# Third normalisation: statistics ahead of the last unit's, scaling on ScalarE, other banks; projection weights split in six pieces during the stages

## The chip, the cores and the metric

The kernel runs on one core of one Trainium2 chip. Time is the device time of one execution in microseconds (us), the median of three runs. A core has TensorE (PE, matrix products), VectorE (DVE), ScalarE (ACT), GpSimd (POOL) and SyncE (SP, which here issues the transfers), each with its own queue of instructions, tied by semaphores.

## The reference, cut to what matters

Two transformer layers run over x of 4 batches x 512 tokens x 256 features in float32. Each layer modulates its normalised input by a shift and a scale computed from a condition, and gates what it adds back.

```python
# layer 0: attention with 16 heads of 128, distances as a bias; then a feed-forward of stages
h = layernorm(x) * (1 + ca) + sa
x = x + ga * L0_attention(h)
h = layernorm(x) * (1 + cb) + sb
# L0_ffn: h = (cos(ph) + sin(ph)) * sigmoid(amp); twice: h = LN(h + h@ent_w@ent_pw); h = LN(h + paths)
x = x + gb * L0_ffn(h)
# layer 1: attention with one head of 256; then a gated feed-forward with decoded weights
h = layernorm(x) * (1 + ca1) + sa1                       # the "third normalisation"
qkv = h @ w_qkv.T + b_qkv                                # 256 -> 3 x 256, the "projections"
x = x + ga1 * (softmax(q @ k.T / 16) @ v @ w_out.T + b_out)
h = layernorm(x) * (1 + cb1) + sb1
x = x + gb1 * L1_ffn(h)
```

## The kernel before

The tokens lie in 16 tiles of 128 (four per batch), x in SBUF for the whole kernel. Products in float32 are made of three float16 products: each operand is split into a high part (rounded to float16) and a low part (the difference), and `split3` adds high x high, high x low and low x high. So every operand of a matmul costs an instruction for its high part, usually on ACT, and one for its low part, on DVE or POOL.

The code around the change is one block of the program (lines 1405 to 1905) with a queue written out by hand for each engine. What orders the work is the order of these lines and the semaphores; there is no planner here.

**The stages.** The feed-forward of layer 0 is four stages over four batches, 16 units `u` (stage `u // 4`, batch `u % 4`). PE multiplies (line 1693) into PSUM banks `2b` and `2b + 1`. DVE takes the statistics of a unit (`statistics(u)`, lines 1830 to 1837), POOL the reciprocal root (`rstd`, L1467, a power), ACT writes the high part scaled (`xn_hi`, L1570), DVE the low part of the unit before (`low`, L1844), and SP issues two transposing transfers per unit (L1423) into `fT_hi` and `fT_lo`, which PE reads one stage, that is four units, later. The last stage, units 12 to 15, has no transposes: DVE multiplies by rstd and gate into `xnq` (`gated(u)`, L1852) and adds this to x for batches 0 and 1 (L1857); POOL does so later for batches 2 and 3 (L1476). In units 0 to 7 POOL also adds the gate's bias to two tiles of x each (L1471).

**The third normalisation** is the object `ln2` of the class `LayerNorm`. It works on two batches at a time, `b0 = 0` for batches 0 and 1 and `b0 = 1` for 2 and 3. On DVE `normalise` takes eight `bn_stats` (L278), combines them (`combine_stats`, L349 to L357), then scales and centres x into `xq` with a `tensor_scalar` per tile (L286); POOL makes rstd between (L308). PE transposes xq through the two banks 6 and 7 (`tensor`, L334; batch 1 waits until batch 0 has been read), DVE modulates out of the banks into `tq` (L295), ACT makes `hT_hi` (L324) and POOL `hT_lo` (L316). All of `ln2` for b0 = 0 stands in DVE's queue behind `gated(15)`.

**The projection weights** `wq1` (256 x 768, as 128 x 2 x 768) are loaded by SP after the transposes of unit 3. ACT makes their high parts after the stages' last `xn_hi`, in two pieces, the first scaled by -16 (L1573) and the second by 16 (L1574). DVE makes the low parts behind the modulation (L1881). PE waits for them, for all gated sums and for the parts of a batch (`wait_parts`), and then runs `projections(0)`, `projections(1)`, the transposes of b0 = 1, and the projections of batches 2 and 3. Projection groups go to banks 0 to 5; batch b waits for slots that DVE has freed (`s_plo`; for batch 0 a plain increment behind the weights' low parts).

Of the kernel before, what the change touches and what calls it, by code (L numbers as in the profile page):

```python
# [21 lines left out]
ALU = mybir.AluOpType  # L22
# [4 lines left out]
P = 128  # L27
# [15 lines left out]
WS = 16.0  # L43
# [59 lines left out]
def build(nc, A):  # L103
# [147 lines left out]
    class LayerNorm:  # L251
# [4 lines left out]
        def __init__(self, tag, xq, tq, banks, layer, scale, shift):  # L256
            self.xq, self.tq, self.banks = xq, tq, banks
            self.layer, self.scale, self.shift = layer, scale, shift

            self.stats, self.vareps, self.rstd, self.xn, self.turned, self.tmp, self.hi, self.lo = (  # L260
                k.sem(f"{tag}_{n}") for n in ("stats", "vareps", "rstd", "xn", "turned", "modulated", "hi", "lo"))
# [11 lines left out]

        def normalise(self, v, b0):
            for sl in range(2):
                b = 2 * b0 + sl
                for t in range(TB):
                    v.bn_stats(stats[:, b * TB + t, :], x[:, b * TB + t, :]).then_inc(self.stats, 1)  # L278
                v.wait_ge(self.stats, (TB + 5) * b + TB)
                combine_stats(v, self.stats, b, (TB + 5) * b + TB, EPS).then_inc(self.vareps, 1)  # L280
            for sl in range(2):
                b = 2 * b0 + sl
                v.wait_ge(self.rstd, b + 1)
                v.wait_ge(self.turned, KT * b + KT)
                for t in range(TB):
                    v.tensor_scalar(self.xq[sl][:, t, :], x[:, b * TB + t, :], mean[:, ds(b * TB + t, 1)],  # L286
                                    rstd[:, ds(b * TB + t, 1)], ALU.subtract, ALU.mult).then_inc(self.xn, 1)

        def modulate(self, v, b0):
            for sl in range(2):  # L290
                b = 2 * b0 + sl
                for c in range(KT):
                    v.wait_ge(self.turned, 2 * KT + KT * b + c + 1)
                    v.wait_ge(self.lo, KT * b + c + 1)
                    v.tensor_scalar(self.tq[sl][:, c, :], self.banks[c][:, :],  # L295
                                    modT[:, self.layer, self.scale + c, ds(b, 1)],
                                    modT[:, self.layer, self.shift + c, ds(b, 1)], ALU.mult, ALU.add
                                    ).then_inc(self.tmp, 1)
# [27 lines left out]
        def tensor(self, pe, b0):  # L326
            for sl in range(2):
                b = 2 * b0 + sl
                for c in range(KT):
                    pe.wait_ge(self.tmp, KT * b + c + 1)  # L330
                    for t in range(TB):
                        if c == 0:
                            pe.wait_ge(self.xn, b * TB + t + 1)
                        ins = pe.transpose(self.banks[c][:, t * P:(t + 1) * P],  # L334
                                           self.xq[sl][:, t, c * P:(c + 1) * P], ident[:, :])
# [975 lines left out]
    tq3 = [n3(f"tq3_{i}", [P, KT, S], F32) for i in range(2)]  # L1311
    ln2 = LayerNorm("ln2", xq3, tq3, bank[6:8], 1, CA, SA)
    s_wq1, s_bout, s_gate3, s_whi3, s_wlo3 = (k.sem(n) for n in ("wq1_in", "bout_in", "gate3_in", "w1_hi", "w1_lo"))
# [92 lines left out]
    with nc.Block() as block:  # L1406
# [34 lines left out]
        def _(g):  # L1441
# [21 lines left out]
            for u in range(NU):  # L1463
# [4 lines left out]
                if st < 3:  # L1468
                    for i in range(2 * u, min(2 * u + 2, NT)):
                        xt = x[:, i, :]  # L1470
                        g.tensor_tensor(xt, xt, gate[:, i // TB * D:(i // TB + 1) * D], ALU.add).then_inc(s_xb, 1)  # L1471
            ln2.gpsimd(g, 0)
            for b in (2, 3):
# [7 lines left out]
        def _(act):  # L1481
# [80 lines left out]
            for u in range(3 * B):  # L1562
# [5 lines left out]
                for t in range(TB):  # L1568
                    i = b * TB + t
                    act.activation(xn_hi[u % 2][:, t, :], stage_bank(b, t), ACT.Copy, scale=rstd[:, i:i + 1]  # L1570
                                   ).then_inc(s_xh, 1)
            act.wait_ge(s_wq1, 32)
            act.activation(wq1_hi[:, :, 0:D], wq1[:, :, 0:D], ACT.Copy, scale=-WS).then_inc(s_whi3, 1)  # L1573
            act.activation(wq1_hi[:, :, D:3 * D], wq1[:, :, D:3 * D], ACT.Copy, scale=WS).then_inc(s_whi3, 1)  # L1574
            act.activation(wo1_hi[:], wo1[:], ACT.Copy, scale=WS).then_inc(s_whi3, 1)
            ln2.scalar(act, 0)

# [18 lines left out]
        def _(pe):  # L1596
# [66 lines left out]
            for u in range(NU):  # L1663
# [17 lines left out]
                for t in range(TB):  # L1681
# [10 lines left out]
                    for i, (a, w) in enumerate(terms):  # L1692
                        ins = pe.matmul(stage_bank(b, t), a, w, start=(i == 0), stop=(i == len(terms) - 1))
                    ins.then_inc(s_mm, 1)
            ln2.tensor(pe, 0)

            def projections(b):
                ln2.wait_parts(pe, b)
                for i in range(2 * KT):
                    pe.wait_ge(s_plo, 6 * b + i + 1)  # L1700
                    split3(pe, bank[i][:, :], [((wq1_hi[:, c, i * P:(i + 1) * P], wq1_lo[:, c, i * P:(i + 1) * P]),
                                                (hT_hi[:, c, ds(b * S, S)], hT_lo[:, c, ds(b * S, S)]))
                                               for c in range(KT)]).then_inc(s_pmm, 1)
                for i in range(2):
# [6 lines left out]
                    ins.then_inc(s_pmm, 1)  # L1711
            pe.wait_ge(s_wlo3, 2)
            pe.wait_ge(s_xm, TB * B)
# [7 lines left out]
        def _(v):  # L1721
# [137 lines left out]
            statistics(0)  # L1859
            for u in range(1, NU):  # L1860
                statistics(u)
                if u - 1 < 3 * B:
# [12 lines left out]
            gated(NU - 1)  # L1875
            ln2.free_slots(v)
            ln2.normalise(v, 0)
            ln2.modulate(v, 0)
            for i, (o, w, sg) in enumerate(((0, D, -WS), (D, 2 * D, WS))):
                v.wait_ge(s_whi3, i + 1)  # L1880
                v.scalar_tensor_tensor(wq1_lo[:, :, o:o + w], wq1[:, :, o:o + w], sg, wq1_hi[:, :, o:o + w],  # L1881
                                       ALU.mult, ALU.subtract).then_inc(s_wlo3, 1)

            v.sem_inc(s_plo, 6)
            v.wait_ge(s_whi3, 3)
            v.wait_ge(s_bc3, 3)
# [399 lines left out]
```

## Time and profile before

| | |
|---|---|
| median of 3 runs | 988.42 us (987.18 to 990.62) |
| profiled execution | 989.59 us, of which the span from first to last instruction is 987.8 |
| PE busy | 908.5 us, 92% |
| DVE busy | 751.4 us, 76% |
| ACT busy | 596.6 us, 60% |
| POOL busy | 649.8 us, 66% |
| mean granted PE clock | 0.962 of full |

Busy time is the sum of an engine's instructions; waits, branches and the issuing of transfers are not counted. The rows further down name a line of the kernel, the engine, the operation, what it writes and reads, and in brackets the idle time before it with what ended that. All times inside the execution are counted from its first instruction. In the names, buffer numbers are left out: `wq` is `wq1`, `xq` is `xq3`.

### The profile page before, as it was taken

Reading aid. Unit: us, or ns where it says so; the run is one execution under the profiler, and the core shown is the slowest. Engines: PE = TensorE matmul, PEld = TensorE weight load, DVE = VectorE, ACT = ScalarE, POOL = GpSimd, SP = SyncE. Lnnn points to the kernel's source line nnn. Section 1 sums busy time; section 2 is a strip of 40 time slices with the busy share of each in tenths; the row PEclk is TensorE's granted clock in tenths of the full one; section 3 lists DMA queues with packets and bytes.
Section 4 is the critical chain, followed back from the end, with each engine's and each line's share of the span. In section 5 each row is a group of like instructions: output and inputs, shape, how many; then the busy total and the mean of one; then the engine's idle time right before and its main releaser. Section 6 shows DMA issues by size and latency. Waiting matters only on the chain. (4 is left out here: it accounts for less than half of the span.)

```text
span 987.8 us, 17126 instructions
## 1 busy us (share of the span) xinstructions
PE 908.5 (92%) x5529; PEld 531.3 (54%) x5529; DVE 751.4 (76%) x1799; ACT 596.6 (60%) x1396; POOL 649.8 (66%) x818
## 2 busy tenths in 40 slices
PE   6998999999999999999999985979994979968998
PEld 4654556656555655555555552544552545534555
DVE  6778998898898889888888897654789745584322
ACT  4788778768868777787676882473331444424231
POOL 2668899989999999998898892213524423555321
PEclk9899999999999999999999996989996898989999
DMA  9455556534443334544354462201860000000001
GB/s 340 143 127 139 132 106 143 108 65 81 81 79 76 70 73 80 82 80 76 59 82 80 79 162 57 84 0 33 171 123 1 1 0 1 0 22 0 22 22 42
DMA packets 206664, 77.12 MB, mean 78 GB/s; under 512 B 198724, under 2 KB 198904, under 8 KB 205944
## 3 DMA queue, kind: packets, MB, share of 16 engines
q1 hardware_dynamic: 206584, 76.14, 35.2%
q8 instruction: 40, 0.66, 0.3%
q14 instruction: 40, 0.33, 0.1%
HBM read 25.74 MB, written 2.12 MB: 28 GB/s over the span
## 5 line engine op out<-in xcount | busy, mean ns | idle before, releaser
L767 POOL TENSOR_TENSOR parts<-prob,parts 128x512 f16<-128x512 f32 (+3 forms) x256 | 247.1, 984 | 10.5 <-ACT parts L854 0.3
L761 POOL TENSOR_SCALAR prob<-prob,sinv 128x512 f32<-128x512 f32 (+3 forms) x256 | 154.2, 602 | 65.4 <-DVE sinv L1063 45.0
L863 ACT ACTIVATE prob<-prob,smin 128x512 f32<-128x512 f32 (+3 forms) x256 | 140.5, 550 | 49.1 <-DVE smin L1044 49.0
L854 ACT ACTIVATE parts<-prob 128x512 f16<-128x512 f32 (+3 forms) x256 | 119.9, 468 | 56.3 <-POOL prob L761 49.9
L1044 DVE CUSTOM_DVE_ANT_0 prob<-bank,alibi 128x512 f32<-128x512 f32 (+3 forms) x256 | 110.9, 485 | 15.9 <-PE bank L99 10.7
L1251 PE MATMUL bank<-turned,v_hi 128*128 128x128 f16 (+3 forms) x512 | 104.4, 305 | 6.8 <-DMA turned<-parts 6.5
L99 PE MATMUL bank<-hT_hi,wqk_hi 128*128 128x512 f16 x256 | 98.1, 383 | 0.4 <-DVE hT_lo L535 0.2
L99 PE MATMUL bank<-hT_lo,wqk_hi 128*128 128x512 f16 x256 | 98.0, 383 | 0.0
L99 PE MATMUL bank<-hT_hi,wqk_lo 128*128 128x512 f16 x256 | 98.0, 383 | 0.0
L1014 DVE TENSOR_SCALAR onehot<-idx,entry,lutb 128x1072 f16<-128x1072 f16 x120 | 83.2, 734 | 0.1
L99 PE MATMUL bank<-k_hi,q_hi 128*128 128x512 f16 (+3 forms) x256 | 74.3, 303 | 6.4 <-DVE q_lo L973 6.3
L1236 PE MATMUL bank<-wo_hi,ctx_hi 128*128 128x256 f16 x256 | 70.7, 276 | 8.5 <-DVE ctx_lo L1059 5.4
L973 DVE SCALAR_TENSOR_TENSOR q_lo<-bank,bcol,q_hi 128x512 f16<-128x512 f32 x64 | 47.8, 747 | 39.9 <-ACT q_hi L831 39.5
L1251 PE MATMUL bank<-turned,v_lo 128*128 128x128 f16 (+3 forms) x256 | 78.0, 305 | 0.0
L99 PE MATMUL bank<-k_lo,q_hi 128*128 128x512 f16 (+3 forms) x256 | 77.5, 303 | 0.0
L99 PE MATMUL bank<-k_hi,q_lo 128*128 128x512 f16 (+3 forms) x256 | 74.1, 302 | 0.0
L1236 PE MATMUL bank<-wo_hi,ctx_lo 128*128 128x256 f16 x256 | 70.8, 276 | 0.0
L1236 PE MATMUL bank<-wo_lo,ctx_hi 128*128 128x256 f16 x256 | 70.7, 276 | 0.0
L747 POOL TENSOR_TENSOR alibi<-dist,slopes 128x512 f32<-128x512 f32 x64 | 66.3, 1037 | 0.1
L846 ACT ACTIVATE ctx_hi<-bank,bcol 128x512 f16<-128x512 f32 x64 | 43.4, 679 | 28.1 <-PE bank L1251 27.5
L1251 PEld LDWEIGHTS bank<-turned,v_hi 128*128 128x128 f16 x512 | 46.2, 99 | 23.3 <-DMA turned<-parts 10.5
L2105 POOL TENSOR_TENSOR mT_lo<-prod,mT_hi 128x512 f32 (+3 forms) x24 | 27.6, 1155 | 46.7 <-ACT mT_hi L2126 46.7
(302 smaller groups left out, 2401.9 us busy)
## 6 DMA issues: line engine op xcount, KB each, us to landing
stage<-in_wqk SPq DMA_DIRECT2D x8, 512.0 KB, 4.3
turned<-parts SPq DMA_TRANSPOSE x256, 2.9
idx<-in_idx SPq DMA_DIRECT2D x1, 2144.0 KB, 14.5
stage<-in_wv SPq DMA_DIRECT2D x4, 512.0 KB, 6.0
stage<-in_wo SPq DMA_DIRECT2D x4, 512.0 KB, 4.0
gate<-gate_rows SPq DMA_DIRECT2D x4, 512.0 KB, 4.2
wmod<-in_wmod SPq DMA_DIRECT2D x3, 512.0 KB, 7.7
wmod<-in_wmod SPq DMA_DIRECT2D x1, 1536.0 KB, 7.8
```

The source lines that it names most:

```text
L99: ins = pe.matmul(out, a, b, start=(i == 0), stop=(i == len(terms) - 1), **kw)
L747: g.tensor_tensor(alibi[slot][:], dist[:], slopes[:, ds(head, 1)].broadcast_to([P, S]), ALU.mult).then_inc(s_alibi, 1)
L761: g.tensor_scalar(part, part, sinv[:, t:t + 1], PS, ALU.mult, ALU.mult).then_inc(s_norm, 1)
L767: g.tensor_tensor(prob_part(1, t), prob[:, SOFF[t]:SOFF[t] + (t + 1) * P], prob_part(0, t), ALU.subtract).then_inc(s_plo0, 1)
L846: act.activation(ctx_hi[:], ctx_bank[:, :], ACT.Identity, bias=bcol[:, ds(2 * H + out_h, 1)]).then_inc(s_chi, 1)
L854: act.activation(prob_part(0, t), prob[:, SOFF[t]:SOFF[t] + (t + 1) * P], ACT.Copy).then_inc(s_phi0, 1)
L863: act.activation(part, part, ACT.Exp, bias=smin[:, t:t + 1], scale=-1.0, accum_out=ssum[:, t:t + 1]).then_inc(s_exp, 1)
L973: v.scalar_tensor_tensor(q_lo[:], q_bank[:, :], bcol[:, ds(head, 1)], q_hi[:], ALU.add, ALU.subtract).then_inc(s_qlo, 1)
L1014: v.tensor_scalar(out, idx16[:, r * DCHUNK:(r + 1) * DCHUNK], entry[:, ds(m, 1)], lutb[:, 1 + part, ds(m, 1)], ALU.is_equal, ALU.mult).the ...
L1044: v.tensor_tensor_reduce(prob[:, SOFF[t]:SOFF[t] + w], score_out[t], alibi[r % 2][:, S - w:S], 1.0 / (WS * WS), 3e38, ALU.add, ALU.min, sm ...
L1236: ins = pe.matmul(oa[t // 2][:, (t % 2) * D:(t % 2 + 1) * D], ch[:, t * P:(t + 1) * P], wh[:, out_h, :], start=(out_first and t % 2 == 0 a ...
L1251: ins = pe.matmul(ctx_bank[:, j * P:512], vp[:, slot, j, col:col + HD], turned_part(part, j), start=(j == 3 and i == 0), stop=(j == 0 and ...
```

## The change

The statistics of `ln2` for batches 0 and 1 move in DVE's queue from behind `gated(15)` to ahead of `statistics(15)`. They now give the negative mean, which POOL multiplies by rstd; ACT then scales and centres with one activation per tile (scale rstd, bias -mean x rstd), eight of them, instead of DVE. POOL does the roots and products of `ln2` behind its root of unit 14. The transposes of b0 = 0 go to banks 2 and 3, and PE waits for the gated sums of batches 0 and 1 ahead of them, and for all four modulations ahead of the third projection group of batch 0. The projection weights are split in six pieces of 128 x 2 x 128: in units 6 to 11 POOL scales a piece in place and ACT copies it to float16, and in units 7 to 12 POOL subtracts for the low part. DVE and the end of ACT's queue lose this work. The split of `wo1` stays where it was.

```diff
-            self.xq, self.tq, self.banks = xq, tq, banks
+            self.xq, self.tq, self.banks = xq, tq, banks if len(banks) == 4 else 2 * list(banks)
...
-        def normalise(self, v, b0):
+        def statistics(self, v, b0, negative=None):
...
-                combine_stats(v, self.stats, b, (TB + 5) * b + TB, EPS).then_inc(self.vareps, 1)
+                combine_stats(v, self.stats, b, (TB + 5) * b + TB, EPS, negative).then_inc(self.vareps, 1)
+
+        def normalise(self, v, b0):
+            self.statistics(v, b0)
...
-                        ins = pe.transpose(self.banks[c][:, t * P:(t + 1) * P],
+                        ins = pe.transpose(self.banks[2 * b0 + c][:, t * P:(t + 1) * P],
...
-    ln2 = LayerNorm("ln2", xq3, tq3, bank[6:8], 1, CA, SA)
+    ln2 = LayerNorm("ln2", xq3, tq3, bank[2:4] + bank[6:8], 1, CA, SA)
+    s_nmr2, s_wscaled = k.sem("ln2_offset"), k.sem("w1_scaled")
+    WPIECES = 6
+    WFIRST = 6
...
-            ln2.gpsimd(g, 0)
+                if WFIRST <= u < WFIRST + WPIECES:
+                    j = u - WFIRST
+                    g.wait_ge(s_wq1, 32)
+                    g.tensor_scalar(wq1_piece(wq1, j), wq1_piece(wq1, j), -WS if j < 2 else WS, 1.0, ALU.mult, ALU.mult
+                                    ).then_inc(s_wscaled, 1)
+                if WFIRST < u <= WFIRST + WPIECES:
+                    j = u - WFIRST - 1
+                    g.wait_ge(s_whi3, j + 1)
+                    g.tensor_tensor(wq1_piece(wq1_lo, j), wq1_piece(wq1, j), wq1_piece(wq1_hi, j), ALU.subtract
+                                    ).then_inc(s_wlo3, 1)
+                if u == NU - 2:
+                    ln2.inverse(g, 0)
+                    for b_ in range(2):
+                        g.wait_ge(ln2.rstd, b_ + 1)
+                        part = slice(b_ * TB, (b_ + 1) * TB)
+                        g.tensor_tensor(mean[:, part], mean[:, part], rstd[:, part], ALU.mult).then_inc(s_nmr2, 1)
+            ln2.split_lo(g, 0)
...
-            act.wait_ge(s_wq1, 32)
-            act.activation(wq1_hi[:, :, 0:D], wq1[:, :, 0:D], ACT.Copy, scale=-WS).then_inc(s_whi3, 1)
-            act.activation(wq1_hi[:, :, D:3 * D], wq1[:, :, D:3 * D], ACT.Copy, scale=WS).then_inc(s_whi3, 1)
+                if WFIRST <= u < WFIRST + WPIECES:
+                    j = u - WFIRST
+                    act.wait_ge(s_wscaled, j + 1)
+                    act.activation(wq1_piece(wq1_hi, j), wq1_piece(wq1, j), ACT.Copy).then_inc(s_whi3, 1)
             act.activation(wo1_hi[:], wo1[:], ACT.Copy, scale=WS).then_inc(s_whi3, 1)
+            for b in range(2):
+                act.wait_ge(s_nmr2, b + 1)
+                for t in range(TB):
+                    i = b * TB + t
+                    act.activation(xq3[b][:, t, :], x[:, i, :], ACT.Identity, bias=mean[:, i:i + 1],
+                                   scale=rstd[:, i:i + 1]).then_inc(ln2.xn, 1)
...
+            pe.wait_ge(s_xm, TB * 2)
             ln2.tensor(pe, 0)
...
+                    if isinstance(b, int) and b == 0 and i == 2:
+                        pe.wait_ge(ln2.tmp, 3 * KT)
...
+                if u == NU - 1:
+                    v.wait_ge(s_xb2, 2)
+                    ln2.free_slots(v)
+                    ln2.statistics(v, 0, mean)
                 statistics(u)
...
-            ln2.free_slots(v)
-            ln2.normalise(v, 0)
             ln2.modulate(v, 0)
-            for i, (o, w, sg) in enumerate(((0, D, -WS), (D, 2 * D, WS))):
-                v.wait_ge(s_whi3, i + 1)
-                v.scalar_tensor_tensor(wq1_lo[:, :, o:o + w], wq1[:, :, o:o + w], sg, wq1_hi[:, :, o:o + w],
-                                       ALU.mult, ALU.subtract).then_inc(s_wlo3, 1)
```

## Rows read from the trace of the kernel before

**Rows 1.** The page, busy time of the engines: us (share of the span) and instructions.
```profile
PE 908.5 (92%) x5529; PEld 531.3 (54%) x5529; DVE 751.4 (76%) x1799; ACT 596.6 (60%) x1396; POOL 649.8 (66%) x818
```

**Rows 2.** Stretches: length, busy us per engine, granted clock, DMA share and GB/s.
```profile
675.50:744.70 69.20, 69.20 (x513) 39.20 (x512) 54.70 (x168) 23.39 (x57) 27.39 (x32) 1.00 0.60 117
744.70:763.10 18.40, 4.18 (x17) 3.04 (x17) 17.58 (x51) 2.52 (x4) 8.25 (x7) 0.61 0.01 1
763.10:769.20 6.10, 6.10 (x15) 2.24 (x16) 2.29 (x3) 1.37 (x2) 6.00 (x3) 0.51 0.00 0
...
786.40:789.60 3.20, 3.20 (x8) 1.23 (x9) 2.83 (x5) 0.35 (x1) 1.95 (x2) 0.50 0.02 5
```

**Rows 3.** Timeline of PE: start, length, instruction, idle before and its releaser.
```profile
744.44 0.27 PE L1693 MATMUL bank<-brow_lo,ones 1*128 1x256 f16 x1
754.39 2.21 PE L334 MATMUL bank<-ident,xq 128*128 128x128 f32 x8 [9.69 <-DVE xq L286]
...
763.10 0.61 PE L99 MATMUL bank<-hT_hi,wq_hi 128*128 128x512 f16 x1 [3.69 <-DVE wq_lo L1881]
```

**Rows 4.** Timeline of DVE from the last stage units to the weights' low parts.
```profile
743.62 1.23 DVE L1857 TENSOR_TENSOR x<-x,xnq 128x1024 f32<-128x1024 f32 x1
744.76 1.41 DVE L1830 BATCH_NORM_STATS2 stats<-bank 128x6 f32<-128x256 f32 x4
...
746.57 3.23 DVE L1852 SCALAR_TENSOR_TENSOR xnq<-bank,rstd,gg 128x256 f32<-128x256 f32 x8
749.72 1.39 DVE L278 BATCH_NORM_STATS2 stats<-x 128x6 f32<-128x256 f32 x4
...
753.83 2.84 DVE L286 TENSOR_SCALAR xq<-x,mean,rstd 128x256 f32<-128x256 f32 x8
756.58 1.52 DVE L295 TENSOR_SCALAR tq<-bank,modT 128x512 f32<-128x512 f32 x2
...
760.18 2.86 DVE L1881 SCALAR_TENSOR_TENSOR wq_lo<-wq,wq_hi 128x512 f16<-128x512 f32 x2
```

**Rows 5.** Groups of POOL by form, whole span: busy us, mean ns, idle before.
```profile
L761 POOL TENSOR_SCALAR prob<-prob,sinv 128x256 f32<-128x256 f32 x64 | 30.9, 483 | 5.8
...
L1467 POOL TENSOR_TENSOR rstd<-vareps,mhalf 128x4 f32<-128x4 f32 x16 | 16.2, 1012 | 40.3 <-DVE vareps L1837 40.3
...
L1471 POOL TENSOR_TENSOR x<-x,gate 128x256 f32<-128x256 f32 x16 | 11.3, 726 | 0.0
...
L480 POOL TENSOR_TENSOR nmr<-nmean,rstd 128x4 f32<-128x4 f32 x6 | 1.2, 202 | 0.5
```

**Rows 6.** Timeline of ACT: in the first normalisation, and in the third.
```profile
44.80 1.08 ACT L500 ACTIVATE xq<-x,nmr,rstd 128x256 f32<-128x256 f32 x2
...
757.42 1.35 ACT L324 ACTIVATE hT_hi<-tq 128x512 f16<-128x512 f32 x2 [23.38 <-DVE tq L295]
```

**Rows 7.** Timeline at the twin, the normalisation of batches 2 and 3.
```profile
782.31 3.09 DVE L295 TENSOR_SCALAR tq<-bank,modT 128x512 f32<-128x512 f32 x4
...
786.37 0.61 PE L99 MATMUL bank<-hT_hi,wq_hi 128*128 x1 [1.82 <-POOL hT_lo L316]
```

**Rows 8.** SP's issues (start, length), and transfers with KB and us to landing.
```profile
701.34 0.58 SPq L1429 DMA_DIRECT2D wq<-in_wqkv  x1
...
717.35 1.23 SPq L1423 DMA_TRANSPOSE fT_lo<-xn_lo  x1
...
wq<-in_wqkv SPq DMA_DIRECT2D x1, 768.0 KB, 4.5
...
fT_lo<-xn_lo SPq DMA_TRANSPOSE x12, 3.2
```

**Rows 9.** hT_lo from 757 to 790 (ns min/median/max), and wq_lo by form.
```profile
L316 POOL TENSOR_TENSOR hT_lo<-tq,hT_hi x8: 1152/1159/2133, 758.1 to 787.2; 128x512 f16<-128x512 f32 x8
...
L1881 DVE SCALAR_TENSOR_TENSOR wq_lo<-wq,wq_hi 128x1024 f16<-128x1024 f32 x1 | 2.2, 2171 | 0.0
...
L1881 DVE SCALAR_TENSOR_TENSOR wq_lo<-wq,wq_hi 128x512 f16<-128x512 f32 x1 | 0.8, 770 | 0.0
```

More of the change, by code:

```diff
@@ L294, in modulate @@
                     v.wait_ge(self.lo, KT * b + c + 1)
-                    v.tensor_scalar(self.tq[sl][:, c, :], self.banks[c][:, :],
+                    v.tensor_scalar(self.tq[sl][:, c, :], self.banks[2 * b0 + c][:, :],
                                     modT[:, self.layer, self.scale + c, ds(b, 1)],
@@ L1311, in build, with wq1_piece @@
     tq3 = [n3(f"tq3_{i}", [P, KT, S], F32) for i in range(2)]
-    ln2 = LayerNorm("ln2", xq3, tq3, bank[6:8], 1, CA, SA)
+    ln2 = LayerNorm("ln2", xq3, tq3, bank[2:4] + bank[6:8], 1, CA, SA)
+    s_nmr2, s_wscaled = k.sem("ln2_offset"), k.sem("w1_scaled")
+    WPIECES = 6
+    WFIRST = 6
+    def wq1_piece(t, j):
+        return t[:, :, j * P:(j + 1) * P]
     s_wq1, s_bout, s_gate3, s_whi3, s_wlo3 = (k.sem(n) for n in ("wq1_in", "bout_in", "gate3_in", "w1_hi", "w1_lo"))
@@ L1711, in projections @@
                     ins.then_inc(s_pmm, 1)
-            pe.wait_ge(s_wlo3, 2)
+            pe.wait_ge(s_wlo3, WPIECES)
             pe.wait_ge(s_xm, TB * B)
@@ L1875, in _ @@
             gated(NU - 1)
-            ln2.free_slots(v)
-            ln2.normalise(v, 0)
             ln2.modulate(v, 0)
-            for i, (o, w, sg) in enumerate(((0, D, -WS), (D, 2 * D, WS))):
-                v.wait_ge(s_whi3, i + 1)
-                v.scalar_tensor_tensor(wq1_lo[:, :, o:o + w], wq1[:, :, o:o + w], sg, wq1_hi[:, :, o:o + w],
-                                       ALU.mult, ALU.subtract).then_inc(s_wlo3, 1)
             v.sem_inc(s_plo, 6)
-            v.wait_ge(s_whi3, 3)
+            v.wait_ge(s_whi3, WPIECES + 1)
             v.wait_ge(s_bc3, 3)
```

## The prediction

> **What bounds the kernel now.** I read the page's engine shares first: TensorE (PE) is busy 92% of the span [rows 1]. A change that touches no matmul can then only win where PE stands idle, so I cut the span into stretches around the edited code [rows 2]. During the sixteen stage units (675.5 to 744.7) PE is busy for all 69.20 us at full clock: 4.32 us a unit, and nothing on another engine shows on the path. In the next 18.4 us, the third normalisation of batches 0 and 1, PE is busy 4.18 us and VectorE (DVE) 17.58 us. This gap is the place. PE's rows show its three parts [rows 3]: last stage matmul issued at 744.44; transposes of batch 0 from 754.39 on (released by xq, DVE's scaling), 2.21 us for eight; first projection matmul at 763.10, released by wq_lo, DVE's split of the projection weights. DVE's rows show one unbroken queue behind that [rows 4]: statistics of unit 15 (744.76), gated sums of units 14 and 15 (746.57), normalisation statistics (749.72), scaling (753.83), modulation (756.58), wq_lo (760.18), behind which only wo_lo follows. So the gap is DVE's queue, and the time is read from it.
>
> **The change part by part.**
> *Order of DVE.* The normalisation statistics move ahead of those of unit 15: 753.83 - 749.72 = 4.11 us change places with 746.57 - 744.76 = 1.81 us and 749.72 - 746.57 = 3.15 us. The sum up to the end of the gated work stays 744.76 + 4.11 + 1.81 + 3.15 = 753.83; I add 0.1 us because the first now waits for DVE's own add into x, which ends at 743.62 + 1.23 = 744.85 [rows 4]. Every instruction of unit 15 gets 4.1 us later. Who waits for them: GpSimd's (POOL) reciprocal root of unit 15, and PE's projections through "all gated" at about 753.9. Neither ends last, as shown below; PE's own stage work is finished by then.
>
> *Scaling leaves DVE.* 756.58 - 753.83 = 2.75 us go from its queue, so modulation starts at 753.9 instead of 756.58, if its transposes are there. That side: the second root starts when both statistics are in, 744.9 + 4.1 = 749.0, plus 1.01 for it [rows 5], then two products mean x rstd of 0.2 each (the same form, nmr, in the first normalisation), the first ready at about 750.4. ScalarE (ACT) then runs eight scalings. The trace of before has this very form on ACT in the first normalisation, a pair in 1.08 us, so at most 0.54 each [rows 6]: four are done at 752.6, eight at 754.7. The eight PE transposes of batch 0 follow the fourth: column half 0 at about 752.9, half 1 some 1.1 later, 754.0 (half of the 2.21 [rows 3]). Modulation needs half 0 at 753.9 and half 1 at 754.7: both met, by 1.0 and 0.7 us. ACT must be free for the first hT_hi 0.84 us after modulation starts, as now (757.42 - 756.58), so at 754.7: met with nothing over. The POOL root of unit 15 starts behind the products at about 750.9 and ends at 751.9, before the gated sums of unit 15 at 752.3.
>
> *Other banks.* Transposes go to banks 2 and 3 and no longer wait for the gated sums of unit 15, which read banks 6 and 7; that wait would otherwise hold them until 753.9 and give half 0 at about 755.0, 1.1 us later than modulation wants it. In return PE waits before its third projection group for the last of the four modulations. These take 760.18 - 756.58 = 3.6 us, so they end at 757.5, before the first group even starts. Cost nothing.
>
> *Weights.* Now 763.10 is set by wq_lo. Without it PE starts at the second hT_lo of batch 0. The twin for batches 2 and 3 shows that distance undisturbed: modulation at 782.31, PE at 786.37, released by hT_lo: 4.06 us [rows 7]. So 753.9 + 4.06 = 757.96. (DVE's release of the projection slots follows its last modulation, 757.5: also earlier.) The work goes to POOL and ACT in units 6 to 12. Per unit POOL gets one scaling of 128x256 and one subtraction of that size: 0.483 (L761) and 0.726 (L1471, an add) [rows 5], 1.2 us. With root 1.01 and, up to unit 7, adds 1.41 that is 3.6 of 4.32 us in unit 7, 2.2 us in units 8 to 11. Bounds: below, 0 us on the path, because the next root still finds POOL free; above, if it did not, a transposed tile lands with room: fT_lo of unit 7 is issued at 717.35 and lands 3.2 us later at 720.6 [rows 8], while PE needs it in unit 11, at 675.5 + 11 x 4.32 = 723.0. That is 2.4 us of room a unit, so I take 0. ACT gets a copy of 128x256, at most the 0.54 of the scaling; it is busy 23.39 of the 69.20 us there [rows 2]. The new POOL wait for the weights comes behind unit 6's matmuls (675.5 + 7 x 4.32 = 705.7) and POOL's root and adds of 2.4 us, so not before 708; the load is issued at 701.34 with 4.5 us to landing, 705.8 [rows 8], wo1's right behind it. SP's queue is not touched.
>
> *What is left over.* wo_lo and hT_lo of batch 1 follow PE's start and are hidden by batch 0's projections. POOL's two adds into x keep it busy to about 769.2 now [rows 2] and move forward with hT_lo; DVE wants them for the statistics of batches 2 and 3, which start 4.11 + 2.75 us ahead of 782.31 [rows 7], at about 775.4, and 5 us earlier after the change: still enough.
>
> **Sum.** By parts: 2.75 - 0.1 = 2.65 at modulation, and 763.10 - (756.58 + 4.06) = 2.46 for wq_lo: 5.1 us. All after PE's start at 763.10 hangs on PE, ACT and DVE in the same order and moves with it. Profiled execution: 989.59 (span 987.8 plus 1.8 outside) - 5.1 = 984.5. It stands 1.2 above the median of 988.42, so for a median I give 988.42 - 5.1 = 983.3.
>
> **A rule about the port.** The rows show hT_lo on POOL at 1.16 us as a rule and 2.13 for one beside wq_lo, and 128x1024 of wq_lo at 2.17 where 128x512 took 0.77 [rows 9]: one waits for the other. The Trainium skill, page "SBUF — State Buffer", section "Who interferes with whom", says that a VectorE instruction with two SBUF inputs contends with a GpSimd instruction that reads SBUF, and the second to issue is blocked until the first ends. Trace and rule agree. The rule speaks against this change where it moves more reads to POOL: DVE's three small steps of each unit's variance include ones with two SBUF inputs, and would stand behind a POOL piece of 0.7 us that is running. By it the sum would be 5.1 less nothing, as DVE is idle for 69.20 - 54.70 = 14.5 us there, 0.9 a unit [rows 2], and at worst 0.7 us per unit against 2.4 of room.
>
> **The clock.** The granted clock is 0.50 to 0.51 when the projections start, for 6.1 us (763.1 to 769.2); at the twin for 3.2 us (786.4 to 789.6) [rows 2]. At half of full clock half of such a time is lost: 3.05 and 1.6 us. The new start can get either: 0 to 1.4 us more gain; the twin, shifted too, could lose 1.4. I add nothing and keep both in the range.
>
> **Rivals.**
> 1. *Only the wq_lo part.* The chain root, product, eight scalings on ACT, hT_hi has no margin, so whatever root, product and scalings take beyond their rows is lost one for one: 2 us more there, and about the wq_lo part alone is left. 5.1 - 2.4 = 2.7 us gain: 985.7. For: nothing over. Against: each row is of the same form. Chance 0.15.
> 2. *Clock pays too.* A shorter low-clock stretch at the projections and no longer one at the twin: 5.1 + 1.4, and if the transposes count as the end of idle, up to 3: 981.0. Chance 0.15.
> 3. *The stages slow down (other side).* Mechanism: POOL's weight pieces hold back the roots, xn_hi, xn_lo and the transposes, and PE waits in units 10 to 15. It decides from the point where POOL's added delay has used 2.4 us of room; it ends slower than before by 3 us only if the sum of delays over units 6 to 12 is 2.4 + 5.1 + 3 = 10.5 us, so 1.5 us a unit, which from unit 8 on means pieces of 2.1 (idle) + 1.5 + 1.2 = 4.8 us instead of 1.2. Price then: 992. Half of it, about 7.5 us, cancels the gain. Against it: four times the rows. Chance 0.06 for slower, 0.05 for level.
> 4. *Given back later.* The shift meets another wait or low clock stretch further on: of PE's 987.8 - 908.5 = 79.3 us of idle [rows 1] only 14.2 lie in this gap, so there are others, and behind each the clock can fall. Two stretches at low clock longer by 3 us each give 3 us back: 986.5. Chance 0.07.
>
> The forecast itself has 0.52. A measurement of this kernel (987.18 to 990.62 in three runs) tells 0.3%, 3 us, from no change: faster is below 985.4. Rival 1 lies on that bound; I count 0.10 of its 0.15 as faster. Faster: 0.52 + 0.15 + 0.10 = 0.77; within: 0.05 + 0.05 + 0.07 = 0.17; slower: 0.06. The range takes the forecast with clock and scatter of about 1.5 us, and rivals 1 and 2 with most of 4: 980.3 to 986.9.
>
> **What would show it.** DVE: statistics of x at about 744.9, modulation at 753.9, no wq_lo behind it. POOL: twelve pieces of 0.5 to 0.8 us in units 6 to 12. PE: no idle before 744.7, transposes from about 751, first projection matmul at 758.0. Wrong would be: PE idle in the stages, a first modulation after 755, a projection start released by ACT or later than 760, or a time above 986.9 with the start at 758.

## The result

The changed kernel takes 983.37 us (median of 15 runs, 981.15 to 987.03) against 988.42 (15 runs, 986.61 to 993.11): a ratio of 0.9944, 95% interval 0.9929 to 0.9958, so 5.1 us less. The profiled execution fell by more, from a span of 987.8 to 979.5 us. Where those 8.3 us are has to be taken apart before any of them is credited to the change.

The timeline of PE in the changed kernel (start, length, instruction, idle before and its releaser), to be laid beside [rows 3] and [rows 7]:

```profile
743.34 0.27 PE L1725 MATMUL bank<-brow_lo,ones 1*128 1x256 f16 x1
750.32 2.71 PE L337 MATMUL bank<-ident,xq 128*128 128x128 f32 x8 [6.71 <-ACT xq L1606]
754.07 1.97 PE L337 MATMUL bank<-ident,xq 128*128 128x128 f32 x8 [1.04 <-DVE tq L298]
757.27 0.59 PE L99 MATMUL bank<-hT_hi,wq_hi 128*128 128x512 f16 x1 [1.24 <-POOL hT_lo L319]
```

The gap from the last stage matmul to the first projection matmul is 757.27 - 743.34 = 13.93 us. Before it was 18.66. The transposes are now released by ACT's scaling and the projections by hT_lo; no wq_lo stands there any more.

DVE, in the same kernel, beside [rows 4]:

```profile
742.52 1.22 DVE L1892 TENSOR_TENSOR x<-x,xnq 128x1024 f32<-128x1024 f32 x1
744.09 1.40 DVE L278 BATCH_NORM_STATS2 stats<-x 128x6 f32<-128x256 f32 x4 [0.35 <-DVE x L1892]
...
748.20 1.41 DVE L1865 BATCH_NORM_STATS2 stats<-bank 128x6 f32<-128x256 f32 x4
...
750.02 3.27 DVE L1887 SCALAR_TENSOR_TENSOR xnq<-bank,rstd,gg 128x256 f32<-128x256 f32 x8
753.21 1.52 DVE L298 TENSOR_SCALAR tq<-bank,modT 128x512 f32<-128x512 f32 x2
755.22 1.66 DVE L298 TENSOR_SCALAR tq<-bank,modT 128x512 f32<-128x512 f32 x2 [0.49 <-PE bank L337]
756.80 0.77 DVE L1920 SCALAR_TENSOR_TENSOR wo_lo<-wo,wo_hi 128x512 f16<-128x512 f32 x1
```

The order is the one written, one unbroken queue but for one new wait of 0.35 us at its head. Modulation starts 9.87 us after the last stage matmul instead of 12.14, and PE 4.06 us after that instead of 6.52. ACT and POOL in the gap:

```profile
749.34 0.35 POOL L1496 TENSOR_TENSOR mean<-mean,rstd 128x4 f32<-128x4 f32 x2
750.17 1.01 POOL L1476 TENSOR_TENSOR rstd<-vareps,mhalf 128x4 f32<-128x4 f32 x1 [0.47 <-DVE vareps L1872]
...
749.58 4.04 ACT L1606 ACTIVATE xq<-x,mean,rstd 128x256 f32<-128x256 f32 x8 [17.85 <-POOL mean L1496]
754.04 1.35 ACT L327 ACTIVATE hT_hi<-tq 128x512 f16<-128x512 f32 x2 [0.43 <-DVE tq L298]
```

ACT does the eight scalings in 4.04 us and then still waits 0.43 us for the modulation: it is not late.

The stretches with their granted clock (length, busy us of PE, PEld, DVE, ACT, POOL, clock; 1.00 is PE's upper level of 2.4 GHz, 0.50 the lower one of 1.2 GHz), beside [rows 2]:

```profile
743.60:757.30 13.70, 4.68 (x18) 3.09 (x18) 12.61 (x41) 6.31 (x12) 5.89 (x8) 0.63 0.00 1
757.30:760.80 3.50, 3.50 (x9) 1.29 (x10) 0.27 (x1) 0.94 (x2) 3.50 (x3) 0.50 0.02 5
760.80:773.50 12.70, 12.70 (x79) 7.55 (x77) 9.43 (x30) 6.01 (x10) 5.51 (x4) 1.00 0.00 1
...
779.00:784.00 5.00, 4.70 (x22) 2.23 (x23) 4.57 (x7) 1.88 (x3) 2.29 (x3) 1.00 0.01 3
```

The low clock lasts 3.5 us at the projections instead of 6.1, and at the twin, where it was 3.2 us, the clock stays full. I call the time from the first projection matmul to the modulation of batches 2 and 3 "the way": 775.24 - 757.27 = 17.97 us, before 782.31 - 763.10 = 19.21.

The profiled 8.3 us then are: stages begin at 673.85 instead of 675.51 (-1.7); stages take 69.49 us from first to last matmul instead of 68.93 (+0.6, one wait of 0.50 us at 708.98 for the transposed fT_lo); gap -4.7; way -1.2; from there to the end 204.26 instead of 205.49 (-1.2). The change edits the code of the gap and, on POOL and ACT, that of the stages; the wait in the stages is for a transfer of unit 4, issued at 702.73, ahead of the first weight piece on POOL at 708.00, and every other profile except that of the six-fold pieces has stages of 68.9 to 69.0 us. The runs below tell whether the other parts are the change's.

### The profile page after: what moved, and what is told of

It reads as the page before. It is cut to its first block and busy times, and to the rows that moved or that the text cites. A ratio compares the mean times of both kernels' runs of the same rounds, so it can differ in the third digit from the quotient of the medians.

```text
span 979.5 us, 17141 instructions
## 1 busy us (share of the span) xinstructions
PE 905.4 (92%) x5529; PEld 530.2 (54%) x5529; DVE 746.3 (76%) x1789; ACT 601.3 (61%) x1408; POOL 655.7 (67%) x832
## 5 line engine op out<-in xcount | busy, mean ns | idle before, releaser
L770 POOL TENSOR_TENSOR parts<-prob,parts 128x512 f16<-128x512 f32 (+3 forms) x256 | 247.1, 984 | 10.5 <-ACT parts L857 0.3
```

The lines of the kernel that those rows point to most:

```text
L770: g.tensor_tensor(prob_part(1, t), prob[:, SOFF[t]:SOFF[t] + (t + 1) * P], prob_part(0, t), ALU.subtract).then_inc(s_plo0, 1)
```

## The experiments

Each is the changed kernel with one edit, but for "filled, adds on POOL", which has two, and "changed, again", which has none. All kernels of a group ran on one chip, beside the kernel before. The markers are read from the same rows of each profile as above (us): "stages" from the first to the last stage matmul, "gap" from there to the first projection matmul, which is the sum of "to modulation" and "then to PE", then the way, and what is left to the end of the span:

| kernel | stages begin | stages | gap | to modulation | then to PE | way | to end | ratio to before (95%) |
|---|---|---|---|---|---|---|---|---|
| before | 675.51 | 68.93 | 18.66 | 12.14 | 6.52 | 19.21 | 205.5 | |
| changed | 673.85 | 69.49 | 13.93 | 9.87 | 4.06 | 17.97 | 204.3 | 0.9944 (0.9929 to 0.9958) |
| weights only | 675.45 | 68.92 | 16.25 | 12.17 | 4.08 | 18.77 | 205.2 | 0.9975 (0.9962 to 0.9988) |
| normalisation only | 673.63 | 68.92 | 16.40 | 9.89 | 6.51 | 18.63 | 205.0 | 0.9987 (0.9970 to 1.0005) |
| old banks | 675.26 | 68.92 | 15.26 | 11.18 | 4.08 | 17.51 | 203.9 | 0.9943 (0.9923 to 0.9963) |
| late statistics | 675.47 | 68.92 | 17.93 | 13.41 | 4.52 | 17.99 | 204.3 | 0.9980 (0.9964 to 0.9996) |
| thirty matmuls in the pause | 676.36 | 68.92 | 13.97 | 9.89 | 4.08 | 18.02 | 204.3 | 0.9937 (0.9922 to 0.9953) |
| adds on POOL | 675.42 | 68.92 | 12.78 | 8.72 | 4.06 | 18.78 | 205.2 | 0.9949 (0.9930 to 0.9968) |
| pieces six times | 676.23 | 75.33 | 15.58 | 11.51 | 4.07 | 17.56 | 203.9 | 1.0005 (0.9991 to 1.0018) |
| pieces three times | 673.55 | 68.93 | 13.95 | 9.88 | 4.07 | 18.16 | 204.4 | 0.9924 (0.9908 to 0.9941) |
| every pause filled | 673.89 | 69.01 | 13.97 | 9.90 | 4.07 | 16.24 | 206.1 | 0.9929 (0.9903 to 0.9955) |
| filled, adds on POOL | 675.33 | 68.92 | 12.81 | 8.73 | 4.08 | 16.24 | 204.1 | 0.9907 (0.9882 to 0.9932) |
| wait per batch | 678.24 | 68.92 | 13.53 | 9.46 | 4.07 | 18.46 | 204.7 | 0.9938 (0.9917 to 0.9959) |
| changed, again | 679.20 | 68.93 | 13.96 | 9.89 | 4.07 | 18.21 | 204.5 | 0.9945 (0.9924 to 0.9967) |

### One half of the change at a time

```diff
# weights only: statistics and scaling as before
-    ln2 = LayerNorm("ln2", xq3, tq3, bank[2:4] + bank[6:8], 1, CA, SA)
+    ln2 = LayerNorm("ln2", xq3, tq3, bank[6:8], 1, CA, SA)
...
+            ln2.free_slots(v)
+            ln2.normalise(v, 0)
             ln2.modulate(v, 0)
```

> The changed kernel with the normalisation as before (statistics and scaling on VectorE behind the last unit's gated sums, banks 6 and 7) and only the weights split in six pieces. Measure of the gap: from the last stage matmul to the first projection matmul, 18.66 us before (744.44 to 763.10) and 13.93 in the changed kernel (743.34 to 757.27). Theory A (two independent parts of VectorE's queue): the first modulation comes 12.1 us after the last stage matmul as before, PE's start 4.06 later, gap 16.2, 2.5 us less than before; time 985.9. Rival B (weights are worth nothing alone, because hT_lo or another wait stands right behind): gap 18 or more, time 988. Rival C (most of the measured 5 us is the clock): the gap shrinks as in A, but the time falls by less than 1 us. By A it must lie between the two kernels, half way.

```diff
# normalisation only: weights as before
             ln2.modulate(v, 0)
+            for i, (o, w, sg) in enumerate(((0, D, -WS), (D, 2 * D, WS))):
+                v.wait_ge(s_whi3, i + 1)
+                v.scalar_tensor_tensor(wq1_lo[:, :, o:o + w], wq1[:, :, o:o + w], sg, wq1_hi[:, :, o:o + w],
+                                       ALU.mult, ALU.subtract).then_inc(s_wlo3, 1)
```

> The changed kernel with the weights split as before (two pieces on ScalarE after the stages, low parts on VectorE behind the modulation) and only the normalisation changed. Theory A: first modulation 9.9 us after the last stage matmul, as in the changed kernel, then 3.6 us of modulation and 2.9 of wq_lo: gap 16.4, time 986.1. With the weights alone at 16.2 both gains then add up to the whole (2.3 + 2.5 of 4.7). Rival B (the parts only pay together, since the low parts were hidden by the scaling): gap 18.6. Rival C (clock): as A in the gap, less than 1 us in time.

Both edits also take back the matching lines of POOL, ACT and PE, which are not shown. Their first projection matmuls:

```profile
760.62 0.58 PE L99 MATMUL bank<-hT_hi,wq_hi 128*128 128x512 f16 x1 [1.25 <-POOL hT_lo L319]
```

```profile
758.95 0.61 PE L99 MATMUL bank<-hT_hi,wq_hi 128*128 128x512 f16 x1 [3.68 <-DVE wq_lo L1907]
```

Gaps of 16.25 and 16.40 where 16.2 and 16.4 were expected. The parts are 2.41 and 2.26 us and add up to 4.67 of 4.73. Each stands where its half says: the weights alone leave modulation at 12.17 and bring PE to 4.08 behind it; the normalisation alone brings modulation to 9.89 and leaves 6.51. Rival B falls for both. The weights alone are faster by the time too (medians 985.27 against 987.46), so rival C falls for them; for the normalisation alone the time cannot say (its interval reaches 1.0005), and rival C is not excluded by it. The gap says what the edit did there.

### Banks and order

```diff
# old banks
-    ln2 = LayerNorm("ln2", xq3, tq3, bank[2:4] + bank[6:8], 1, CA, SA)
+    ln2 = LayerNorm("ln2", xq3, tq3, bank[6:8], 1, CA, SA)
...
-            pe.wait_ge(s_xm, TB * 2)
+            pe.wait_ge(s_xm, TB * 4)
...
-                    if isinstance(b, int) and b == 0 and i == 2:
-                        pe.wait_ge(ln2.tmp, 3 * KT)
```

> The changed kernel with the transposes of batches 0 and 1 back in banks 6 and 7, so that PE waits for all gated sums ahead of them; everything else as changed. Theory A: the four transposes of half 0 (about 1.1 us at the low clock) now follow the gated sums instead of lying under them: first modulation 1.1 us later, 11.0 after the last stage matmul, gap 15.0, time 984.5. Rival D (ScalarE's eight scalings set the modulation, the banks add nothing): gap 13.9.

```diff
# late statistics
-                if u == NU - 2:
+                if u == NU - 1:
                     ln2.inverse(g, 0)
...
-                if u == NU - 1:
-                    v.wait_ge(s_xb2, 2)
-                    ln2.free_slots(v)
-                    ln2.statistics(v, 0, mean)
                 statistics(u)
...
+            ln2.free_slots(v)
+            ln2.statistics(v, 0, mean)
             ln2.modulate(v, 0)
```

> The changed kernel with the normalisation's statistics back behind the last gated sums on VectorE, roots and products of GpSimd behind its last root, scaling still on ScalarE. Theory A: VectorE's queue is the same length, but root (1.0), products (0.35) and four scalings (2.1) and the transposes no longer lie under the gated sums: first modulation 13.4 us after the last stage matmul, ScalarE busy with the scalings until 15.0 so that hT_hi is 0.7 late, gap 18.1, about 4 us more than the changed kernel, time 987.5. Rival E (only the length of VectorE's queue counts, not its order): gap 13.9, time 983.4.

With the old banks modulation is at 11.18, 1.3 us later than changed: the transposes come behind the gated sums, as expected (11.0). Rival D falls. The time doesn't show it: the ratio is as good as the changed kernel's, with a way of 17.51, the shortest without filling; 1.3 us lie within its interval (0.9923 to 0.9963), so that the banks' worth is shown for the gap alone. With late statistics the gap is 17.93 (expected 18.1), so rival E falls too, and hT_hi is what is late, as ACT's rows show: there is no idle between the last scaling and hT_hi.

```profile
755.16 4.04 ACT L1606 ACTIVATE xq<-x,mean,rstd 128x256 f32<-128x256 f32 x8 [22.39 <-POOL mean L1496]
759.11 1.14 ACT L327 ACTIVATE hT_hi<-tq 128x512 f16<-128x512 f32 x2
```

So ACT's scaling without the earlier statistics is a loss: a gap of 17.93 against 16.25 with the weights alone. Order and new banks are what puts root, product, scaling and transposes under the gated sums.

### How much the stages bear on POOL

```diff
+                    for r in range(5):                     # 2 in the second kernel
+                        g.tensor_tensor(wq1_piece(wq1_lo, j), wq1_piece(wq1, j), wq1_piece(wq1_hi, j), ALU.subtract
+                                        ).then_inc(s_again, 1)
+                        g.wait_ge(s_again, 5 * j + r + 1)
                     g.tensor_tensor(wq1_piece(wq1_lo, j), wq1_piece(wq1, j), wq1_piece(wq1_hi, j), ALU.subtract
                                     ).then_inc(s_wlo3, 1)
```

> The changed kernel with the subtraction of each weight piece on GpSimd done six times instead of once, so 0.4 + 6 x 0.67 + 0.5 = 4.9 us of pieces a unit instead of 1.1. It measures the room that the stages have for GpSimd. Theory J (room of about 2.4 us): GpSimd's queue is too long by 3.1 us in unit 7, 1.6 in units 8 to 11 and 1.2 in unit 12, together 10.7 us, of which 2.4 are absorbed: the stages, 68.9 us from first to last matmul, grow to about 77, and the time to about 991, slower than before. Rival K (the stages wait for nothing of GpSimd's as PE is their bound): 69 us and 983.4.

> As the last, but three times instead of once: 0.4 + 3 x 0.67 + 0.2 = 2.6 us of pieces a unit. Theory J: only unit 7 (with root and adds of 2.4 us) is too long, by 0.8 us, which the room of 2.4 us takes and unit 8 gives back: the stages stay at 68.9 us and the time at 983.4. If the room were much smaller than 2.4 us they would grow by up to 0.8 us. Rival L (each microsecond on GpSimd in the stages costs in proportion): 1.5 x 6 = 9 us.

Three times instead of once costs nothing in the stages (68.93) nor in the gap (13.95), so rival L falls. Its ratio, 0.9924 from four runs, is better than the changed kernel's, which shows how far medians of few runs scatter here. Six times costs 8.0 us in the two together: stages 75.33, so +6.4 where +8.1 was expected (77), and gap 15.58, +1.6. Rival K falls. POOL's queue is full, and PE waits twice for the transposes:

```profile
719.57 1.02 POOL L1477 TENSOR_TENSOR rstd<-vareps,mhalf 128x4 f32<-128x4 f32 x1
...
725.53 1.02 POOL L1477 TENSOR_TENSOR rstd<-vareps,mhalf 128x4 f32<-128x4 f32 x1
...
732.95 0.28 PE L1730 MATMUL bank<-wst_hi,fT_hi 128*128 128x256 f16 x1 [0.49 <-DMA fT_lo<-xn_lo]
738.64 0.28 PE L1730 MATMUL bank<-wst_hi,fT_hi 128*128 128x256 f16 x1 [1.30 <-DMA fT_lo<-xn_lo]
...
751.56 0.27 PE L1730 MATMUL bank<-brow_lo,ones 1*128 1x256 f16 x1
...
753.94 1.41 DVE L278 BATCH_NORM_STATS2 stats<-x 128x6 f32<-128x256 f32 x4 [0.35 <-DVE x L1897]
```

and, in its stretches, the clock falls behind these pauses while PE is fully busy again:

```profile
735.00:738.00 3.00, 2.34 (x18) 1.22 (x16) 2.44 (x8) 0.00 (x0) 2.76 (x5) 1.00 0.91 173
738.00:741.00 3.00, 2.36 (x13) 1.26 (x14) 1.55 (x4) 2.39 (x6) 2.68 (x5) 0.69 0.01 1
741.00:744.00 3.00, 3.00 (x14) 1.11 (x13) 2.40 (x8) 0.00 (x0) 2.77 (x5) 0.50 0.92 181
```

Only 1.8 of the 6.4 us are waits. The rest is that low clock: PE is busy 73.8 us in these stages instead of 69.2. The other part comes out behind the stages: units 13 to 15 pass late through POOL and DVE, and the statistics of x start 753.94 - 751.56 = 2.38 us after the last stage matmul where the changed kernel has 744.09 - 743.34 = 0.75. A unit takes 725.53 - 719.57 = 5.96 us on POOL against 4.32.

The room of 2.4 us can be read here too. The fT_lo of unit 9 is issued 729.76 - 676.23 = 53.53 us after the stages begin, 3.05 us later than in the kernel before (725.99 - 675.51 = 50.48), and PE waits 0.49 us for it: 2.6 us were room. Its root is 4.7 us late by the same count (725.53 - 676.23 against 720.13 - 675.51); the difference is taken up between root and transfer.

By the time the kernel is level with before (989.47 us, 1.0005), about 6 us above the changed one (0.9945). So the slower rival had its mechanism, though the low clock makes most of the price, and that price came out lower than its 992; it needs six subtractions where the change has one.

### The clock

```diff
             pe.wait_ge(s_xm, TB * 2)
+            for i in range(30):
+                pe.matmul(bank[i % 2][:, :], wst_hi[:, 3, 0, 0:P], hT_hi[:, 0, 0:S], start=True, stop=True)
             ln2.tensor(pe, 0)
```

> The changed kernel with thirty matmuls of 128x512 added on PE between the last stage matmul and the transposes, into banks 0 and 1, which are free there; their results are overwritten by the projections. They fill the 7.0 us in which PE stands idle (30 x 0.216 = 6.5 us). Theory F (the clock is a term of its own): the gap stays 13.9 us, no low clock at the projections, so that the way from the first projection matmul to the modulation of batches 2 and 3 shrinks from 17.5 to 19.2 us in the profiles so far to about 16.2; time about 2 us below the changed kernel, 981.3. Rival G (the clock falls again in the idle of 1.0 and 1.2 us between and behind the transposes): the way stays at 17.5 or more and the time at 983.4. Rival H (the added matmuls hold back the transposes): gap above 14.2.

Theory F failed here: way 18.02, rival G (and gap 13.97, so not H). The pause is filled (PE busy 6.00 of 6.00), but the clock falls behind it, among the transposes: it is 1.00 up to 756.0, after a pause of 1.60 us between the first eight transposes and the next, and 0.54 in the microsecond after that. The rows behind the pauses:

```profile
756.03 1.96 PE L337 MATMUL bank<-ident,xq 128*128 128x128 f32 x8 [1.60 <-DVE tq L298]
759.25 0.59 PE L99 MATMUL bank<-hT_hi,wq_hi 128*128 128x512 f16 x1 [1.26 <-POOL hT_lo L319]
```

The next kernel has every pause filled:

```diff
+            def fill(n):
+                for i in range(n):
+                    pe.matmul(bank[i % 2][:, :], wst_hi[:, 3, 0, 0:P], wst_hi[:, 1, :, :].rearrange("p c d -> p (c d)"),
+                              start=True, stop=True)
+            fill(30)
-            ln2.tensor(pe, 0)
+            ln2.tensor(pe, 0, fill)    # 1 before each of three transposes, 6 and 3 in the waits for modulation
+            fill(5)
```

> The changed kernel with matmuls whose results are overwritten in every pause of PE between the last stage matmul and the first projection matmul: thirty as before, one before each of three transposes, six and three in the two waits for a modulation, five behind the transposes. Their moving operand is a stage weight. The run with thirty alone had the clock fall at about 756 and so paid for it. Theory F (no low clock if no pause is left): way from the first projection matmul to the modulation of batches 2 and 3 about 16.2 us instead of 18.0, gap 13.9 to 14.2, time 981.6. Rival G (what keeps the clock up is not reached by this): way 17.5 to 18.8, time 983.4.

Stretches with thirty matmuls, and then with every pause filled:

```profile
744.00:750.00 6.00, 6.00 (x33) 2.79 (x32) 5.51 (x22) 0.00 (x0) 1.01 (x1) 1.00 0.01 3
750.00:757.00 7.00, 4.82 (x23) 2.68 (x22) 6.59 (x19) 4.95 (x10) 2.62 (x5) 0.93 0.00 1
757.00:762.00 5.00, 3.74 (x12) 1.60 (x11) 2.32 (x3) 1.62 (x3) 5.00 (x5) 0.50 0.00 0
```

```profile
750.00:757.00 7.00, 6.29 (x34) 3.19 (x35) 6.69 (x13) 5.72 (x11) 3.42 (x4) 1.00 0.00 1
757.00:760.00 3.00, 3.00 (x15) 1.37 (x14) 0.92 (x2) 1.03 (x2) 3.00 (x3) 1.00 0.00 0
760.00:763.00 3.00, 3.00 (x20) 1.74 (x18) 1.53 (x3) 1.72 (x3) 3.00 (x2) 1.00 0.01 3
...
778.00:784.00 6.00, 6.00 (x22) 2.44 (x21) 3.64 (x7) 2.06 (x3) 1.16 (x2) 0.74 0.00 0
```

Now the way is 16.24 (expected 16.2), 1.7 us less, at full clock throughout, with the gap unchanged. So the low clock is a term of its own of about that size. It is not this one profile alone: over its six runs the mean granted clock is 0.974 to 0.977, over the changed kernel's ten on the same chip 0.965 to 0.972. But this profile then gets a low clock at the twin, and its time from there to the end is 206.09: here 1.8 us came back 20 us later. What decides that stays open: in the next section's kernel with the same filling PE is busy 1.70 of the 3.90 us from the modulation of batches 2 and 3 on, in this one 1.71, and there the clock stays full (204.1 to the end). The ratio of 0.9929 does not set the kernel apart from the changed one.

### A shorter queue on DVE

```diff
-                if b < 2:
-                    v.wait_ge(s_xm, TB * b + TB)
-                    xb = x[:, b * TB:(b + 1) * TB, :]
-                    v.tensor_tensor(xb, xb, xnq[b % 2][:], ALU.add).then_inc(s_xb2, 1)
...
+                if u in (NU - 3, NU - 2):                  # on POOL, behind its root
+                    b_ = u - NU + 3
+                    g.wait_ge(s_xm, TB * b_ + TB)
+                    xb = x[:, b_ * TB:(b_ + 1) * TB, :]
+                    g.tensor_tensor(xb, xb, xnq[b_ % 2][:], ALU.add).then_inc(s_xb2, 1)
```

> The changed kernel with the adds into x of batches 0 and 1 (1.22 us each) moved from VectorE to GpSimd (about 2.35 each, behind its roots of units 13 and 14); statistics of each batch wait for its own add. Theory A (the gap is the length of VectorE's queue, every us off it is a us off the gap): the 0.35 us wait of the statistics for the add ahead goes, and most of one add; the other lay in a pause for PE. First modulation 8.5 us after the last stage matmul instead of 9.87, gap 12.6, time 982.1. Rival I (the chain root, product, eight scalings on ScalarE, hT_hi takes over, as it had only 0.43 us to spare): gap 13.3 to 13.9, and the first hT_hi waits for nothing on VectorE.

> The last together with the adds into x of batches 0 and 1 on GpSimd (alone: gap 12.78). By theory A and F both: gap 12.8 to 13.0, way 16.2 us, so 1.1 + 1.8 us below the changed kernel: 980.5. If one of the two brings nothing in this company: gap 13.9 or way 18.

The second has 25 matmuls in the long pause instead of thirty. Gap 12.78 and 12.81, expected 12.6 and 12.8 to 13.0: another 1.15 us off DVE's queue come off the gap, and ACT still waits 0.38 us for the modulation, so rival I falls. The small miss of the first, 0.18 us, may have a row. One of DVE's small steps, with two SBUF inputs, stands until POOL's add is over:

```profile
743.21 2.35 POOL L1497 TENSOR_TENSOR x<-x,xnq 128x1024 f32<-128x1024 f32 x1 [0.55 <-DVE xnq L1894]
...
744.48 1.10 DVE L354 TENSOR_TENSOR half_var<-stats 128x4 f32<-128x4 f32 x1
...
747.47 0.17 DVE L354 TENSOR_TENSOR half_var<-stats 128x4 f32<-128x4 f32 x1
```

744.48 + 1.10 = 745.58, POOL's end is 743.21 + 2.35 = 745.56; the same step took 0.17 with POOL quiet. Not all of the 0.93 us can count: the statistics of batch 1, next in the queue, need that add anyway, and start at 746.04, 0.48 us after its end.

The adds on POOL alone bring nothing in the time (0.9949 against 0.9944 for the changed kernel). Its profile shows where the 1.15 us went: the way is 18.78 and the rest 205.2, 0.8 and 0.9 us more than in the changed kernel's first profile, with a mean granted clock of 0.82 in the 8.1 us from 779.80 on, behind the twin's transposes, where that one has 1.00. With both edits the kernel has the lowest median of all: 979.43 us, 0.9907 (0.9882 to 0.9932) of before, against 0.9945 (0.9924 to 0.9967) for the changed kernel on the same chip. The intervals touch, but five of its six runs are below the lowest of the other's ten. Gap and way are both at their expected values.

### The wait that the sum missed, and the kernel once more

```diff
-                    v.wait_ge(s_xb2, 2)
                     ln2.free_slots(v)
-                    ln2.statistics(v, 0, mean)
+                    ln2.statistics(v, 0, mean, s_xb2)      # each batch waits for its own add
```

> The changed kernel with the statistics of batch 0 waiting for the add into x of batch 0 alone, and those of batch 1 for that of batch 1, instead of both for both. Theory M (the 0.35 us by which the prediction missed the modulation is the wait for the end of the add just issued, 742.52 + 1.22, begun statistics at 744.09): the wait is covered by the 2 us of batch 0's statistics, the statistics follow the add by 1.15 us instead of 1.57, first modulation 9.5 us after the last stage matmul instead of 9.87, gap 13.55. Rival N (the first statistics would start late whatever they wait for): gap 13.93. The time can't tell 0.4 us: 983.0.

```profile
746.35 1.23 DVE L1894 TENSOR_TENSOR x<-x,xnq 128x1024 f32<-128x1024 f32 x1
747.50 1.40 DVE L280 BATCH_NORM_STATS2 stats<-x 128x6 f32<-128x256 f32 x4
```

The statistics start 1.15 us after the add instead of 1.57, modulation at 9.46, gap 13.53: theory M to 0.05 us, and rival N falls.

> The changed kernel itself once more, beside the three others on the same chip. Theory A: gap 13.9 again, as it hangs on VectorE's queue alone. The way from the first projection matmul to the modulation of batches 2 and 3 (17.97) and the time at which the stages start (673.85) are not the change's: they may come out anywhere in the 17.5 to 19.2 and 673.5 to 676.4 of the profiles so far. Rival P (the 8.3 us by which the profiled span fell belong to the change): stages start at 673.9 again and the span is 979.5 again.

Gap 13.96, way 18.21, stages beginning at 679.20, span 984.8. The same program has spans 5.3 us apart, all of it ahead of the stages: rival P falls.

## Why the prediction was right, point by point

- **The median**: 983.3 forecast, 983.37 measured. Part of this is luck: the profile carries 4.7 us in the gap, not 5.1, and the rest of the medians' difference of 5.05 is within their scatter. Range and direction held.
- **DVE's queue is the gap**: shown. Undone, halved or shortened, the gap followed in the ten profiles that had an expectation for it within 0.3 us. For the six-fold pieces 77 us of stages were expected; they took 75.3, and the gap, for which nothing was forecast, 1.6 more.
- **Scaling off DVE, 2.75 - 0.1**: the term that was mis-sized. It came to 12.14 - 9.87 = 2.27. I took the wait for DVE's own add as 0.09 us, the add's end against the start of the next instruction. It is 0.42: the statistics start 0.35 us after the add ends in the trace, 1.57 after it started, where an instruction that doesn't wait for it starts 1.15 after. The run with a wait per batch took this back: modulation at 9.46, which is the forecast 753.9 - 744.44.
- **Weights, 2.46**: 6.52 - 4.06 = 2.46, and 4.06 us from modulation to PE was exact (the half with the weights alone brought 2.41); the twin was the right row to take it from.
- **ACT's chain with no margin** (rival 1): it had 0.43 us. I bounded a scaling by half a pair, 0.54 us. That is too much: each lasts 0.585 us in the trace, but the next starts before it ends, so that eight took 4.04, one each 0.49. (The forecast's 750.4 for the first product is the second's, too; 749.0 + 1.01 + 0.2 is 750.2.) Late statistics showed the rival's mechanism.
- **Banks, nothing lost and 1.1 us won**: 1.3 measured in the gap, not visible in the time. The guard ahead of the third projection group shows no wait.
- **POOL in the stages, 0 us**: right. The six-fold run shows 2.6 us of room behind the issue of fT_lo where 2.4 were forecast; three-fold pieces fit and six-fold ones don't. **Rival 3** had the right mechanism, but put the price at waits alone, where most of it was low clock, and calls 7.5 us half of 10.5.
- **The rule about the port**: in the changed kernel every small step of DVE in the stages with weight pieces took 0.15 to 0.17 us, so they hold no case that cost time. Where POOL was given the adds, one small step was blocked for 0.9 us, until POOL's instruction ended, and at most 0.5 of it lay in the queue that bounds. The Trainium skill, page "SBUF — State Buffer", section "Who interferes with whom", states such blocking for a VectorE instruction with two SBUF inputs beside a GpSimd one that reads SBUF. This row (1.10 us instead of 0.17) agrees with it.
- **The clock, 0 with 1.4 either way**: the way ranged from 17.5 to 19.2 with the gap known, and full clock gave 16.2, so low clock took 1.3 to 3.0 us of it in every profile in which not every pause was filled. Whether the change itself shortens it stays open. Those with its new banks and not every pause filled have 17.6 to 18.8, those on the old banks 17.5 and 18.8, and before, with 19.21, has only one profile, whose mean granted clock of 0.962 is below that of each of its 64 runs beside the experiments (0.964 to 0.972). At the twin the clock is full in both profiles of the changed kernel and low in that one of before, as forecast by **rival 2**, but this too rests on the one profile. The rival is neither shown nor excluded for the median.
- **Given back later** (rival 4): not seen in the changed kernel. It is seen in the kernel with every pause filled (1.8 us) and in the one with the adds on POOL (0.9 us), each with a low clock at the twin; the two halves of the change have it too (0.82 and 0.83), with 205.2 and 205.0 us to the end.

## What to carry to other kernels

When one engine's queue spans a gap of the bound engine, price an edit by what leaves that queue, and take the distance from its last instruction to the bound engine from an undisturbed copy of the same code. Here the second term held to 0.05 us, and the first missed by 0.4, the wait for an instruction just issued. Moving a step to an idle engine pays only if its input is ready early; here, beside the weights' split, ACT's scaling was worth 2.3 us of the gap with the earlier statistics and the other banks (1.0 with the old banks) and cost 1.7 us without the earlier statistics. A wait for an instruction that the same engine has just issued can cost more than its length in the trace (1.57 us for an add of 1.22), so put an independent one between.

## What the runs showed of the hardware that I had not expected

- A DVE add of 128x1024 lets the next instruction start 1.15 us after its own start if that doesn't wait for it, and 1.57 us if it does.
- PE's clock fell from its upper level (2.4 GHz) to the lower one (1.2 GHz) without a long pause. With thirty matmuls in the 7 us pause it fell at about 756.1, and the longest idle between them and that point was 1.60 us, in the row of the transposes shown above; PE had been busy 1.84 of the 4.00 us from 752 to 756. With the pieces six times it fell at about 739.1, behind the only two idles of the stages, 0.49 and 1.30 us; PE had been busy 2.34 of the 3.00 us from 735 to 738.
- The same program began its stages anywhere between 673.55 and 679.20 us over the kernels that share all code up to there, so that a single pair of spans can't tell 5 us. The gap, a distance between two rows of one profile, repeated to 0.05 us (13.93 to 13.97 in the five kernels that leave it as changed); the way, with its low clock, did not.
